# Two-layer graph kernel: output blocks in groups of four banks, adjacency in column halves, B by row-block pairs, u kept on chip

### What does this kernel compute?

```python
def reference(x, adj, sf, weight, wgt_alpha, act_alpha, act_alpha2):   # x 2048x512, adj 2048x2048, fp32
    # layer 0: 4-bit activations, 3-bit weights
    wq = quant(clip((weight - mean(weight)) / std(weight) / wgt_alpha, -1, 1), 7 levels)
    xq = round(minimum(x / act_alpha, 1) * 15)
    s  = relu(xq @ wq * scales)
    q  = round(minimum(s / act_alpha2, 1) * 15)
    x1 = layernorm(x + (adj @ q) * scales)
    # layer 1
    A   = (adj + adj.T) * 0.5 + eye
    d   = where(sum(A, 1) > 0, sum(A, 1) ** -0.5, 0)
    y   = (adj @ (d[:, None] * A * d[None, :])) @ x1     # computed as adj @ u, u = d * (B @ (d * x1))
    return layernorm(x1 + y)
```

### What does the change do?

All large products now run in groups of four output blocks in four banks. In the first superblock and in B @ z the inner loop goes over the four outputs of one k; the other superblocks go block by block. The adjacency is loaded, summed and searched for its maximum in column halves, and the transposes of the next superblock are put at fixed places among the matmuls of the one before. z is made of x1 without the degrees, at once after the layernorm, and parked in DRAM for 12 of 16 blocks; the degree scale d goes into B's rows. B is made per pair of row blocks and group of 512 columns (1 MB per load instead of 512 KB). u stays on chip, with one copy inside SBUF. The four scalars are loaded to one partition and spread by a matmul with ones. The loops of the engines are written out.

```diff
-            for i, a in enumerate((sf, wgt_alpha, act_alpha, act_alpha2)):
-                sp.dma_start(parb[:, i:i + 1], a.partition_broadcast(P)).then_inc(ld_par, 16)
+                sp.dma_start(par[0:1, i:i + 1], a.rearrange("(a b) -> a b", a=1)).then_inc(ld_par, 16)
...
+            def load_nat(S, j, h):
+
+                if S > 0:
+                    sp.wait_ge(tb_ready, (S - 1) * NB + 8 * h + 8)
+                    sp.wait_ge(rs_done, (S - 1) * 2 * J + h * J + j + 1)
+                sp.dma_start(nat[:, j, h * (N // 2):(h + 1) * (N // 2)], adj_half[S * J + j, h]).then_inc(ld_nat[j][h], 16)
...
+            def load_pair(n):
+
+                if n >= 2:
+                    sp.wait_ge(b_done, 2 * (n - 1))
+                else:
+                    sp.wait_ge(s1_ready, NB)
+                G, p = n // H, n % H
+                sp.dma_start(sa[:, n % 2, :, :], adj_pair[p, :, :, G * F:(G + 1) * F]).then_inc(ld_sa[n % 2], 16)
...
-            for k in range(H - 1):
-                sp.dma_start(z[:, H + k, :, :], u_d[k]).then_inc(ld_u[k], 16)
+            sp.wait_ge(u_free, NZD)
+            sp.wait_ge(u_ready, NB)
+            sp.dma_start(z[:, H:NZD, :, :], ust).then_inc(ld_ust, 16)
...
+            def z_low(m):
+
+                pool.wait_ge(ln_out, m + 1)
+                pool.wait_ge(zh_done, m + 1)
+                zm = z_home(m)
+                nc.gpsimd.tensor_tensor(zm[:, 1, :], x1t[:, m % 2, :], zm[:, 0, :], ALU.subtract).then_inc(zl_done, 1)
...
+            def b_high(n):
...
+                for kk in range(2):
+                    if n >= 2:
+                        act.wait_ge(b_used, 2 * (n - 2) + kk + 1)
+                    k = 2 * (n % H) + kk
+                    nc.scalar.activation(bb[:, n % 2, 0, kk, :], sa[:, n % 2, kk, :], ACT.Copy,
+                                         scale=dk[:, k:k + 1]).then_inc(bh_done, 1)
...
+            for b in range(NB):
+                if b >= 1:
+                    clip(b - 1)
+                if b % 2 == 1 and b + 5 < NB:
+                    clip_x(b + 5, 2)
+                if b + 3 < NB:
+                    x_lo(b + 3)
+                if 2 <= b < 10:
+                    row_max(0, (b - 2) % J, (b - 2) // J)
...
+            for k in range(NB):
+                if k < 5:
+                    turn(0, *range(7 + 2 * k, min(9 + 2 * k, NB)))
+                if k == 9:
+                    turn(1, 0, 1)
+                if k == 10:
+                    turn(1, 2)
+                if k == 11:
+                    spread(1)
+                if k >= 12:
+                    turn(1, *range(3 * (k - 11), 3 * (k - 10)))
+                pe.wait_ge(at_done, k + 1)
+                pe.wait_ge(q_done, k + 1)
+                if k == 0:
+                    pe.wait_ge(s1_free, NB)
+                for m in range(J):
+                    times_q(m, k)
+            turn(1, 15)
...
+            def times_z(n):
+
+                G, p = n // H, n % H
+                for kk in range(2):
+                    k = 2 * p + kk
+                    pe.wait_ge(b_done, 2 * n + kk + 1)
...
+            order = list(range(H)) + list(range(NZD, NB)) + list(range(H, NZD))
...
+            for k in order[:H]:
+                for b in range(J):
+                    times_u(b, [k], ps[:, y_bank(b), :], full, x5_ready)
+            for b in range(J):
+                times_u(b, order[H:], ps[:, y_bank(b), :], full, x5_ready)
```

More of the change, by code:

```diff
@@ L235, in superblock @@
[L235 to L244, removed]
@@ L247, in _ @@
[L247 to L259, removed]
@@ L261, in _ @@
[L261 to L276, removed]
@@ new lines, in _ @@
+            load_rows(0)
+            load_rows(1)
+            for j in range(2):
+                for h in range(2):
+                    load_nat(0, j, h)
+            load_rows(2)
+            for j in range(2, J):
+                for h in range(2):
+                    load_nat(0, j, h)
+            load_rows(3)
+            load_rows(4)
+            for j in range(J):
+                load_nat(1, j, 0)
+            load_x(0)
+            load_x(1)
+            for j in range(J):
+                load_nat(1, j, 1)
@@ new lines, in _ @@
+            for j in range(J):
+                load_nat(2, j, 0)
+            load_x(2)
+            load_x(3)
+            for j in range(J):
+                load_nat(2, j, 1)
+            store(0)
+            store(1)
+            load_x(4)
+            store(2)
+            load_x(5)
+            store(3)
+            load_pair(0)
+            load_pair(1)
+            load_x(6)
+            store(4)
+            load_x(7)
+            for j in range(J):
+                load_nat(3, j, 0)
@@ new lines, in _ @@
+            store(5)
+            load_x(8)
+            store(6)
+            for j in range(J):
+                load_nat(3, j, 1)
+            for m in range(7, NZD - 1):
+                load_x(m + 2)
+                store(m)
+            for k in range(NZD - 2):
+                load_z(k)
+            load_x(NZD + 1)
+            store(NZD - 1)
+            load_z(NZD - 2)
+            load_z(NZD - 1)
+            load_pair(2)
+            load_x(NZD + 2)
+            store(NZD)
+            load_pair(3)
@@ L311, in _ @@
+            for m in range(NB - 1):
+                i = m % 2
+                sp.wait_ge(ln_out, NB + m + 1)
+                sp.dma_start(out_blk[m], x1t[:, i, :]).then_inc(st_x1[i], 16)
+                if m + 2 < NB:
+                    sp.wait_ge(x5_free, m + 1)
+                    sp.dma_start(xe[:, i, :], x1_d[m + 2]).then_inc(ld_xe[i], 16)
             sp.wait_ge(last_out, 1)
@@ L340, in levels @@
                 nc.gpsimd.tensor_scalar(xr[:, b, :], xr[:, b, :], BITS_A, MAGIC, ALU.mult, ALU.add).then_inc(x_int, 1)
-            for b in range(H):
+            for b in range(6):
                 levels(b)
@@ new lines, in x1_out @@
+            def x1_out(m):
+                normalise(m)
+                i = m % 2
+                if m >= NZD:
+                    act.wait_ge(tb_ready, NS * NB)
+                elif m >= 2:
+                    act.wait_ge(st_z[i], 16 * (m // 2))
+                nc.scalar.activation(z_home(m)[:, 0, :], ts[:, i, :], ACT.Identity, scale=rv[:, i, 1:2],
+                                     bias=rv[:, i, 2:3]).then_inc(zh_done, 1)
+            def b_high(n):
+                act.wait_ge(dg_done, 1)
+                if n < 2:
+                    for i in range(2):
+                        act.wait_ge(st_z[i], 16 * (NZD // 2))
+                if n % H // 2 == n // H:
+                    act.wait_ge(diag, 4 * (n // H) + 2 * (n % 2) + 2)
+                else:
+                    act.wait_ge(add2, n + 1)
+                for kk in range(2):
[4 more added lines that the diff above has]
+                                         scale=dk[:, k:k + 1]).then_inc(bh_done, 1)
@@ L434, in normalise @@
-            def normalise(m, i, used):
-                act.wait_ge(nmr_done, m + 1)
-                act.wait_ge(st_x1[i], used)
-                nc.scalar.activation(x1t[:, i, :], ts[:, i, :], ACT.Identity, scale=rv[:, i, 1:2],
-                                     bias=rv[:, i, 2:3]).then_inc(ln_out, 1)
-            def split_adj(S, first):
-                act.wait_ge(sc_done, S + 1)
-                for k in range(NB):
-                    at_high(S, k)
-                    if k == LEAD - 1 and first:
-                        relu(NB - 1, 1)
-                    if k == 3 * NB // 4 - 1 and not first:
-                        normalise(S * J - 1, (J - 1) % 2, ST0 + 32 * S - 16)
@@ L450, in superblock @@
-            def superblock(S, first):
-                split_adj(S, first)
-                if first:
-                    sum_rows(S, 0)
-                    sum_rows(S, 1)
-                at = 0
-                for j, rows in ((0, 1), (1, 2), (2, 1)):
-                    normalise(S * J + j, j % 2, ST0 + 32 * S + 16 * (j // 2))
-                    if first and j == 0:
-                        sum_rows(S, 2)
-                        sum_rows(S, 3)
-                    for jj in range(at, at + rows):
-                        sum_rows(S + 1, jj)
-                    at += rows
@@ L546, in _ @@
-            with act.Fori(0, NB // 2 - 1) as g:
-                for i in range(2):
-                    normalise(NB + 2 * g + i, i, ST0 + 16 * (NB // 2) + 16 * g)
-            normalise(2 * NB - 2, 0, ST0 + 16 * (NB - 1))
+            x_hi(2)
+            for b in range(NB):
+                if b >= 1:
+                    relu(b - 1)
+                if b + 3 < NB:
+                    x_hi(b + 3)
+                if 2 <= b < 10:
+                    sum_rows(0, (b - 2) % J, (b - 2) // J)
+                if b == 13:
+                    at_high(0, 0, 1)
+                if b > 13:
+                    at_high(0, b - 12)
@@ new lines, in _ @@
+            relu(NB - 1)
+            at_high(0, 4, 5, 6, 7, 8)
+            sum_rows(1, 0, 0)
```

(331 more changed lines are left out.)

725 lines of the change are left out of this document (274 added, 451 removed).

### What does the profiler show before the change?

One profiled execution on the slowest core, in us unless ns is written; L12 is line 12 of the kernel. 1 busy time (PEld: TensorE's weight loads), 2 busy tenths in 40 slices (PEclk: granted clock), 3 DMA queues, 4 the chain that ended last, 5 costly groups with the idle time before them and its releaser, 6 DMA issues.

```text
span 550.6 us, 8455 instructions
## 1 busy us (share of the span) xinstructions
PE 526.7 (96%) x2606; PEld 275.9 (50%) x2606; DVE 317.8 (58%) x438; ACT 186.2 (34%) x296; POOL 69.1 (13%) x152
## 2 busy tenths in 40 slices
PE   4999997999999998999999999999899999999996
PEld 4888744646547443444444443444344444444455
DVE  3898876767788887888887778760121121121121
ACT  2555976737559563222223222320001001001000
POOL 1563020010110312000000000000001001001001
PEclk8999998999999999999999999999899999999999
DMA  5920264182371553423423433435111111211211
GB/s 202 408 115 1 78 251 170 39 332 88 137 301 46 188 183 103 113 78 113 114 78 112 139 108 98 139 107 163 48 39 53 62 38 48 66 38 44 70 39 38
DMA packets 51617, 63.15 MB, mean 115 GB/s; under 512 B 2960, under 2 KB 35728, under 8 KB 49552
## 3 DMA queue, kind: packets, MB, share of 16 engines
q1 hardware_dynamic: 50960, 60.83, 33.1%
q0 software_dynamic: 640, 2.10, 1.0%
HBM read 52.43 MB, written 10.49 MB: 114 GB/s over the span
## 4 chain that ended last, share of the span: by engine, by line
PE 61%; DMA 13%; DVE 11%; issue 6%; ACT 5%; POOL 2%; SPq 1%; DVEq 0%; POOLq 0%; ACTq 0%
PE ps L1056 27%; PE ps L1015 11%; PE ps L1034 9%; DMA sa<-in_adj_dram 7%; PE ps L971 5%; PE ps L981 4%; DVE bb L829 3%; ACT bb L498 2%; DVE sa L736 2%; PE ps L1071 2%; DMA bb<-x_scratch 1%; DMA xe<-in_x_dram 1%; DMA parb<-in_L_gnn_act_alpha_dram 1%; DMA u_scratch<-x1t 1%; PE ps L957 1%
## 5 line engine op out<-in xcount | busy, mean ns | idle before, releaser
L1034 PE MATMUL ps<-nat,bb 128*128 128x512 f16 x768 | 167.6, 379 | 4.7 <-DVE bb L829 4.7
L1034 PEld LDWEIGHTS ps<-nat,bb 128*128 128x128 f16 x768 | 73.8, 98 | 98.3 <-DVE bb L829 8.5
L707 DVE SCALAR_TENSOR_TENSOR ts<-ps,c,xe 128x512 f32<-128x512 f32 x31 | 23.2, 749 | 143.3 <-PE ps L1056 133.5
L1015 PE MATMUL ps<-q_u,at_hi 128*128 128x512 f16 x256 | 97.7, 382 | 0.7 <-DVE at_lo L698 0.5
L1015 PE MATMUL ps<-q_u,at_lo 128*128 128x512 f16 x256 | 97.5, 381 | 0.0
L437 ACT ACTIVATE x1t<-ts,rv 128x512 f32<-128x512 f32 x31 | 25.1, 810 | 185.2 <-POOL rv L359 185.2
L1056 PE MATMUL ps<-nat,at_hi 128*128 128x512 f16 x240 | 71.4, 379 | 2.3 <-DMA nat<-u_scratch 2.3
L1056 PE MATMUL ps<-q_u,at_hi 128*128 128x512 f16 x240 | 72.7, 385 | 0.0
L498 ACT ACTIVATE bb<-sa,bsc 128x1024 f16<-128x1024 f32 x32 | 36.7, 1147 | 78.1 <-DVE sa L742 39.4
L728 DVE SCALAR_TENSOR_TENSOR sa<-at_hi,inv_a,sa 128x1024 f32<-128x1024 f32 (+1 forms) x32 | 41.0, 1282 | 19.6 <-DMA sa<-in_adj_dram 19.4
L698 DVE SCALAR_TENSOR_TENSOR at_lo<-ps,s_a,at_hi 128x512 f16<-128x512 f32 (+1 forms) x64 | 45.7, 745 | 8.0 <-ACT at_hi L424 6.0
(11 more groups left out here) (108 smaller groups left out, 469.5 us busy)
## 6 DMA issues: line engine op xcount, KB each, us to landing
nat<-in_adj_dram SPq DMA_DIRECT2D x16, 1024.0 KB, 8.0
sa<-in_adj_dram SPq DMA_DIRECT2D x32, 512.0 KB, 4.0
xe<-in_x_dram SPq DMA_DIRECT2D x16, 256.0 KB, 5.2
x_scratch<-x1t SPq DMA_DIRECT2D x16, 256.0 KB, 2.7
xe<-x_scratch SPq DMA_DIRECT2D x16, 256.0 KB, 2.7
out_dram<-x1t SPq DMA_DIRECT2D x16, 256.0 KB, 2.0
at_hi<-in_x_dram SPq DMA_DIRECT2D x3, 1024.0 KB, 11.9
bb<-x_scratch SPq DMA_DIRECT2D x12, 256.0 KB, 3.5
```

What stands on the lines that cost most here:

```text
L1015: mm = nc.tensor.matmul(ps[:, OUT + j % 2, :], a[:, k, bass.ts(S * J + j, P)], q_sb[:, k, :], start=(k == 0 and a is at_hi), stop=(k == NB ...
L1034: mm = nc.tensor.matmul(ps[:, OUT + parity, :], bb[:, h, a, kk, :], z[:, k, t, :], start=(k == 0 and a + t == 0), stop=(k == NB - 1 and a ...
```

### How fast was the old version?

| what | value |
|---|---|
| measured time, median of 3 | 550.37 us (549.57 to 550.74) |
| the profiled execution's own time | 552.33 us |
| its span | 550.6 us |
| TensorE matmuls busy | 526.7 us (96%) |
| VectorE busy | 317.8 us (58%) |
| ScalarE busy | 186.2 us (34%) |
| GpSimd busy | 69.1 us (13%) |
| matmuls of stage three (L1034), 768 | 167.6 us |
| PE's share of the chain that ended last | 61% |
| DMA's share of that chain | 13% |
| mean granted TensorE clock | 0.983 |

### Did it help?

The edit cost 8.1% of the run time.

The changed kernel took 595.07 us (592.83 to 595.61) against 550.04 us for the kernel before: ratio 1.081 (95% interval 1.0779 to 1.0841), 45 us slower. The forecast was 538 us, faster.

The account below looks back on a forecast made before the run. The prediction took TensorE, busy over 95% of the span, as the bound, so only gaps and slow stretches could shrink: -5 - 1.5 - 4 - 3 - 1.5 + 3 = -12, giving 538 us, range 530 to 549.

Parts of the forecast that it names:

- Making B just keeps up with TensorE, 10.4 us per two pairs, and 1.5 us are saved: In B: load 5.5 plus VectorE 4.9 us per two pairs just meets TensorE's 10.4; 1.5 of 3.0 us idle saved.
- the way in which I saw the kernel become slower (575 us by slow loads): In B: 1 MB loads landing in 8.0 us make two pairs 12.9 us against 10.4, costing 37 us; slower given 0.07.
- The wait ahead of the second superblock returns about 5 us: From 80 to 100 us: column halves and transposes spread between matmuls return about 5 us of idle and slow-clock time.
- new waits for the scales cost 3: First stage: more VectorE work per block and a first stall for the scales in the new order add 3 us.
- Making z in the first pass returns 1.5 us at B's start: From 200 to 220 us: TensorE idles 1.7 us while back-loaded x1 is split; z made earlier returns 1.5.
- The scalars by four small loads and a matmul save 3 us at the start: At the start: the scalar loads' broadcast takes 6.97 us; four small loads and a ones matmul save about 3.
- u on chip returns 4 us: From 380 to 400 us: 2.3 us idle at clock 0.91 for u's return trip; keeping u on chip saves 4.
- the forecast gain of 12 us: Whole kernel: the sum of all predicted savings and the added cost, -12 us; faster given 0.90.

### Why was the prediction wrong: one release of a buffer is lost per group?

**The cause.** The kernel took 595.1 us against 550.0, 45 us more, and 31 us of it is one wrong wait in making B. ScalarE fills four slots of B that TensorE frees; TensorE counts a semaphore up for each freed slot, but for the last slot of each group of four outputs it counts another one. ScalarE goes on as if all had counted, so it waits one slot too late after the first group, two after the second and three after the third, when the slot awaited is the one that TensorE is at work on. The last group then ran one slot at a time, TensorE, ScalarE, VectorE, 4.4 us per slot instead of 2.6 (70.7 us for 41.5 us of matmuls). With nothing altered but the slot that is awaited, the changed kernel took 563.9 us instead of 595.1, and TensorE's idle time for B fell from 34.1 to 7.2 us.

**Making B just keeps up with TensorE, 10.4 us per two pairs, and 1.5 us are saved: the step that failed.** I worked out rates of load, VectorE and TensorE, and never followed the counts of the semaphore that returns the buffer. TensorE's wait for B did not fall by 1.5 us, it rose from 4.7 to 34.1 us. The rates were fine. Even the load that I feared was no trouble: I had taken a pair for 1 MB where it is 512 KB, landing in 3.6 us; the way in which I saw the kernel become slower (575 us by slow loads) named the right stage and the wrong reason. With the wait put right, B @ z took 175.3 us, and 170.2 us when the last superblock's loads were also issued earlier and the third pair of B was made earlier, against 172.1 us before the change. The page "Perfetto Trace Analysis" of the Trainium skill, under "Optimization Strategy", says that the same gap repeating on the engine that should be saturated can mean too few buffers. The trace agrees in part: gaps of 1.60 and 1.68 us repeat, and the edit that removed them added no buffer, it only let the four that were there be used.

**The wait ahead of the second superblock returns about 5 us, and new waits for the scales cost 3: the gain turned into a later loss, and the cost was too small.** Column halves did remove that wait, which had idled TensorE for 3.6 us. But TensorE now waited 2.4 us at 98 us for VectorE to empty the first of the four banks, which it did only after it had split the whole second superblock, and 1.1 us more at 124 us (read from the trace; no run tries it), and a wait for a scale came back two superblocks on as a gap of 11.7 us. The loads of the last superblock could have gone out at 136 us and went out at 151 us, since they stood in one queue behind stores that waited for layernorm results. Issued earlier, they brought the time from 595.1 to 587.9 us and left a gap of 5.3 us, by the chain of that kernel since a load of x now stood behind them. The whole stage adj @ q became 9.4 us longer. I had read only what the loads wait for, not what stands before them in SyncE's order.

**Making z in the first pass returns 1.5 us at B's start: also the other way.** Before the change that gap was 1.66 us; after, 6.45 us. The third pair of B stood behind the layernorms of blocks 14 and 15 on ScalarE and VectorE. With the awaited slot and the loads put right, moving it ahead of them took the gap from 6.2 to 2.6 us and the time from 555.4 to 551.3 us.

**The scalars by four small loads and a matmul save 3 us at the start: 1.7, and lost again.** The first matmul of x came at 16.33 instead of 18.05 us, but the stage behind it took 3.8 us longer. TensorE idled 2.7 us in it, where it had hardly idled before: 1.1 us for x blocks whose load is now issued behind four loads of the adjacency and landed after 11.9 us, and 1.6 us for the first superblock's maximum and split. Also, 36 transposes of the adjacency now stand in this stage instead of 20. This was read from the traces and not tried by itself.

**u on chip returns 4 us: right.** adj @ u went from 175.6 to 171.5 us, and no gap is left where u's return trip had been.

**The balance.** With the right slot awaited, the last superblock's loads issued earlier and the third pair of B made earlier, the kernel took 551.3 us, the same as before the change within 0.3% (ratio 0.9998 to runs of the kernel before taken beside it, 551.8 us). It won 4.1 us in adj @ u, 2 us in B @ z and 0.8 us at the start, and lost 2.7 us in the stage of x and the weights and 2.9 us in adj @ q. So the forecast gain of 12 us was too high by nearly its whole size even without the fault; the fault, the order of the loads and the place of the third pair made the other 44.

### What carries over to other kernels?

When a semaphore stands for free buffers, count its increments over a whole group and check them against the value that the other side waits for: a missing one is harmless at first and takes a buffer away each time round, and shows as gaps that grow by steps at group borders while the work stays the same. Rates of engines and loads do not show it. Where loads and stores share one queue, list what each load stands behind, and what those wait for, before believing that an earlier condition makes an earlier load.

### What did the runs show of the hardware?

A small load pays for large ones ahead of it in its queue. With the last superblock's loads issued earlier, 256 KB of x took 9.58 us to land behind 2 MB of adjacency and 1 MB for two pairs of B, against a median of 3.8 us for such loads in the same kernel. The page "DMA: Bandwidth & Descriptors" of the Trainium skill, under "Queues, rings and completion order", says that each engine of the DMA takes the descriptors of a ring in order, and this load agrees with it.

An idle gap can cost more than itself. In the kernel after, behind the gap of 6.45 us, TensorE ran at a granted clock of 0.50 (1.2 GHz instead of 2.4) in the window below, 12 matmuls in 4.73 us instead of 2.59 us:

```profile
231.00:236.00 5.00, 4.73 (x12) 1.72 (x13) 2.27 (x5) 0.81 (x2) 0.00 (x0) 0.50 0.54 168
```

Behind the gap of 5.3 us that was left with the earlier loads it was 0.50 over 4 us too, and behind the gap of 2.6 us in the kernel with all three edits 0.54 over 3 us. In the last group of B the gaps of 1.60 to 1.96 us between slots went on for 70 us, and the granted clock over 360 to 400 us was still 0.96. Of the 16 slots one, at 395.22 us, took 4.14 us instead of 2.76: there, short gaps cost little more than their own length.
